# Mixture-of-experts stage behind an alignment: later gates, four homes for Gelu's results, low rows moved between engines, a bias block in four pieces

**Profile.** The page is one execution under the profiler, slowest core; times in us unless marked ns, Lnnn a source line. Parts: engine busy times, 40 slices in busy tenths (PEclk is TensorE's granted clock), DMA queues, the critical chain, the costliest instruction groups (busy, mean ns, idle before and its releaser), DMA issues.

```text
span 251.6 us, 5292 instructions
## 1 busy us (share of the span) xinstructions
PE 160.9 (64%) x1239; PEld 106.2 (42%) x1240; DVE 178.5 (71%) x940; ACT 135.8 (54%) x335; POOL 98.1 (39%) x164
## 2 busy tenths in 40 slices
PE   1495007999800001465744999668799999999990
PEld 0241003343300000364321333257799999987640
DVE  2854499999994682588779985279388888883056
ACT  4535003999100402348996769448388888882031
POOL 8700004000000002401187787887286766677020
PEclk9999655999975555555559799999799999999998
DMA  6102589913403000000112441251423232110635
GB/s 186 46 1 84 88 95 341 333 49 56 90 3 72 28 0 0 4 3 0 43 53 84 159 140 53 81 142 48 137 73 94 76 93 76 34 42 26 196 142 167
DMA packets 34355, 21.62 MB, mean 86 GB/s; under 512 B 15055, under 2 KB 30377, under 8 KB 34325
## 3 DMA queue, kind: packets, MB, share of 16 engines
q1 hardware_dynamic: 31078, 15.71, 24.5%
q0 software_dynamic: 2272, 4.24, 5.1%
q10 hardware_dynamic: 975, 1.33, 1.5%
HBM read 12.10 MB, written 8.57 MB: 82 GB/s over the span
## 4 chain that ended last, share of the span: by engine, by line
PE 35%; DVE 31%; POOL 11%; issue 8%; DMA 6%; ACT 6%; DVEq 1%; SPq 1%; ACTq 0%
POOL sorted_dram L763 10%; PE bank L1152 7%; PE bank L1153 6%; PE bank L1154 6%; DVE arena_b L1366 6%; DVE arena_c L1357 5%; DVE arena_f L1361 4%; DVE arena_c L1358 3%; PE bank L1108 2%; DVE arena_f L1368 2%; PE bank L1049 2%; PE bank L1051 2%; ACT x_sb L911 2%; PE bank L1085 2%; PE bank L1289 1%
## 5 line engine op out<-in xcount | busy, mean ns | idle before, releaser
L802 POOL DMA_INDIRECT expert_dram<-arena_d,arena_f x39 | 40.2, 1031 | 19.8 <-PE bank L1215 10.3
L985 ACT ACTIVATE arena_f<-bank,up_bias 128x256 f32<-128x256 f32 (+1 forms) x92 | 33.1, 447 | 2.7 <-PE bank L1154 1.3
L1152 PE MATMUL bank<-arena_a,up_hi 128*128 128x256 f16 (+2 forms) x108 | 30.6, 289 | 3.2 <-ACT x L900 2.2
L1154 PE MATMUL bank<-arena_a,up_lo 128*128 128x256 f16 (+2 forms) x108 | 30.5, 288 | 0.0
L1153 PE MATMUL bank<-arena_a,up_hi 128*128 128x256 f16 (+2 forms) x108 | 30.3, 286 | 0.0
L1152 PE MATMUL bank<-down_hi,arena_d 128*128 x156 | 29.4, 224 | 0.7 <-DVE arena_g L1678 0.6
L1678 DVE TENSOR_TENSOR arena_g<-arena_f,arena_d 128x512 f16<-128x512 f32 (+1 forms) x46 | 28.3, 615 | 1.6
L1154 PE MATMUL bank<-down_hi,arena_g 128*128 x156 | 28.8, 224 | 0.0
L1153 PE MATMUL bank<-down_lo,arena_d 128*128 x156 | 28.8, 224 | 0.0
L742 POOL COPY met_at<-arena_b 32x3 f16 (+1 forms) x26 | 4.0, 181 | 60.0 <-DVE arena_b L1426 55.5
L1085 PE MATMUL bank<-arena_b,minus_one 128*128 (+1 forms) x26 | 3.9, 184 | 35.2 <-issue 35.2
(11 more groups left out here) (291 smaller groups left out, 437.7 us busy)
## 6 DMA issues: line engine op xcount, KB each, us to landing
arena_f<-sorted_dram SPq DMA_DIRECT2D x16, 130.0 KB, 2.2
arena_d<-in_L_ffn_up_w SPq DMA_DIRECT2D x6, 256.0 KB, 5.6
arena_d<-in_L_ffn_down_w SPq DMA_DIRECT2D x5, 256.0 KB, 5.7
sorted_dram<-padding SPq DMA_DIRECT2D x9, 130.0 KB, 2.6
x_sb<-in_x SPq DMA_DIRECT2D x4, 256.0 KB, 4.5
arena_c<-row_and_place SPq DMA_DIRECT2D x4, 256.0 KB, 2.8
arena_b<-expert_dram SPq DMA_DIRECT2D x4, 256.0 KB, 4.7
arena_c<-expert_dram ACTq DMA_DIRECT2D x4, 256.0 KB, 5.7
```

The source lines that it names most:

```text
L802: pool.indirect_dma_start(out=expert_dram.ap(), in_=y_row[:, j % Y_SLOTS, n, :], in_offset=None, out_offset=bass.IndirectOffsetOnAxis(ap=p ...
L985: last = act.activation(hid[:, k, m, cols], banks[UP_BANK + HALVES * k + m][:, cols], ACT.Gelu, bias=bias, scale=1.0 / WSCALE)
L1152: pe.matmul(o, a_hi, b_hi, start=start, stop=False)
L1154: return pe.matmul(o, a_lo, b_hi, start=False, stop=stop)
```

**Timings so far.**

- time, median of 3: 252.22 us (252.14 to 252.54)
- the profiled execution's own time: 253.38 us
- its span: 251.6 us
- busy TensorE (matmul) / VectorE / ScalarE / GpSimd: 160.9 / 178.5 / 135.8 / 98.1 us
- mean granted TensorE clock: 0.826

**Task.**

```python
def _L0_ffn_ref(x, gate_w, bias, up_w, up_b, down_w, down_b, sw_up, sb_up, sw_down, sb_down):
    ...
    scores = jax.nn.sigmoid(xf @ gate_w + bias)
    top_scores, top_idx = jax.lax.top_k(scores, K)
    top_scores = top_scores / (jnp.sum(top_scores, axis=-1, keepdims=True) + 1e-06)
    w = jnp.zeros((T, E), dtype=xf.dtype).at[jnp.arange(T)[:, None], top_idx].add(top_scores)
    up = jnp.einsum('th,ehi->tei', xf, up_w) + up_b
    hact = jax.nn.gelu(up, approximate=False)
    eo = jnp.einsum('tei,eih->teh', hact, down_w) + down_b
    combined = jnp.einsum('teh,te->th', eo * 0.1, w)
    shared = (jax.nn.gelu(xf @ sw_up + sb_up, approximate=False) @ sw_down + sb_down) * 0.1
    out = (shared + combined).reshape(b, s, h)
    out = out / (jnp.max(jnp.abs(out), axis=-1, keepdims=True) + 1e-06)
    return out
...
x = x + _L0_xattn_ref(ctx_1024, _layernorm(x, axis=-1))
x = x + _L0_ffn_ref(_layernorm(x, axis=-1), ...)
```

**Modification.** Four things. The gates (16 columns of weights for the down biases) are made by VectorE after the ninth piece of the shared stage and turned by TensorE before the last two batches of down products, and ScalarE copies them out behind the second-to-last batch's result; before, all three stood within the first batch. Gelu's results have four homes in place of two, and ScalarE keeps a batch's down result at another place in its order. VectorE makes the low rows of batches 2 and 3, each with one subtraction, in place of GpSimd for batch 3; those of batch 2 move behind the first two pieces of the shared stage. The block that spreads the biases over all tiles before the first expert tile becomes four blocks of one batch each, behind expert tiles 12, 15, 18 and 20.

```diff
--- before.py
+++ after.py
@@ -80,6 +80,8 @@
 HALF_TURNS = 64
 BY_PARTS = EXPERT_TILES - 2
 LOADED = 8
+G_HOMES = 4
+BIASES_AFTER = 12, 15, 18, 20
 WSCALE = 256.0
 OUT_SCALE = 0.1
 
@@ -272,7 +274,11 @@
         x_row, at = within(arena_f, B * S, (ROW_HOMES, PARTS * (H + 2)))
         x_row = x_row.rearrange("p k (n d) -> p k n d", n=PARTS)
         hid_lo, at = within(arena_g, 0, (SLOTS, HALVES, I * PARTS // HALVES), F16)
-        shared_g, at = within(arena_g, at, (2, S))
+        shared_g = []
+        for n in range(G_HOMES - 1):
+            home, at = within(arena_g, at, (S,))
+            shared_g.append(home)
+        shared_g.append(within(arena_c, TILES * (H + 2), (S,))[0])
         shared_lo = []
         for b in range(B - 1):
             half, at = within(arena_g, at, (NCH, S), F16)
@@ -490,9 +496,6 @@
         def casts_by_act(n):
             return sum(not cast_by_dve(k) for k in range(n + 1))
 
-        def low_after(b):
-            return 1 + HALVES * (b if b < BY_DVE else b - 1)
-
         def parts(j):
             return 1 if j in HALF_AT else PARTS
 
@@ -603,10 +606,10 @@
             sp.wait_ge(ffn_const_ready, 1)
             pad(slice(PAD_ROW, PAD_ROW + ET))
             for b in range(B):
-                if b == BY_DVE:
-                    sp.wait_ge(row_lo_by_dve, 1)
+                if b < BY_DVE:
+                    sp.wait_ge(row_lo_by_pool, 1 + HALVES * b)
                 else:
-                    sp.wait_ge(row_lo_by_pool, low_after(b))
+                    sp.wait_ge(row_lo_by_dve, b - BY_DVE + 1)
                 sp.dma_start(row_and_place2[:, batch_tiles(b), 0:H], row_and_place[:, batch_tiles(b), 0:H]
                              ).then_inc(second_in[b], 16)
                 if b == EARLY_BATCHES - 1:
@@ -757,8 +760,8 @@
                 for t in range(t0, t1):
                     if k and t % TPB == 0:
                         pool.wait_ge(second_in[t // TPB], 16)
-                    elif t >= TPB and t % TPB == 0 and t // TPB != BY_DVE:
-                        pool.wait_ge(row_lo_by_pool, low_after(t // TPB))
+                    elif TPB <= t < BY_DVE * TPB and t % PARTS == 0:
+                        pool.wait_ge(row_lo_by_pool, (t - TPB) // PARTS + 2)
                     src = row_and_place2 if k else row_and_place
                     pool.indirect_dma_start(
                         out=sorted_dram.ap(), in_=src[:, t, :], in_offset=None,
@@ -783,8 +786,7 @@
             scatter(0, 2 * TPB, 3 * TPB, early_scattered)
             pool.wait_ge(slots_ready, TOP + 2)
             scatter(1, TPB, 3 * TPB, early_scattered)
-            low_rows(3 * TPB)
-            low_rows(3 * TPB + PARTS)
+            pool.wait_ge(row_lo_by_dve, 2)
             for k in range(TOP):
                 scatter(k, EARLY_BATCHES * TPB, TILES, late_scattered)
 
@@ -955,20 +957,20 @@
                 for n in range(B * NCH):
                     act.wait_ge(s_up_done, n + 1)
                     b, c = n // NCH, n % NCH
-                    if n >= 2:
-                        act.wait_ge(s_hid_ready, n - 1)
-                    act.activation(shared_g[:, n % 2, :], banks[S_UP_BANKS[n % len(S_UP_BANKS)]][:], ACT.Gelu,
+                    if n >= G_HOMES:
+                        act.wait_ge(s_hid_ready, n - G_HOMES + 1)
+                    act.activation(shared_g[n % G_HOMES], banks[S_UP_BANKS[n % len(S_UP_BANKS)]][:], ACT.Gelu,
                                    bias=up_bias[:, E, n % NCH:n % NCH + 1], scale=1.0 / WSCALE).then_inc(s_gelu_done, 1)
                     if not cast_by_dve(n):
                         act.wait_ge(s_gelu_done, n + 1)
-                        act.activation(shared_hi[b][:, c, :], shared_g[:, n % 2, :], ACT.Copy).then_inc(s_hi_ready, 1)
-                    if n == NCH - 1:
+                        act.activation(shared_hi[b][:, c, :], shared_g[n % G_HOMES], ACT.Copy).then_inc(s_hi_ready, 1)
+                    if n == 3 * NCH:
+                        keep_down(0)
+                for b in range(1, B):
+                    keep_down(b)
+                    if b == B - 2:
                         act.wait_ge(gatesT_in_psum, 1)
                         act.activation(gatesT[:], banks[GATES_BANK][:, 0:TILES * E], ACT.Copy).then_inc(gatesT_ready, 1)
-                    if n % NCH == NCH - 1 and n >= 3 * NCH - 1:
-                        keep_down(n // NCH - 2)
-                for b in range(B - 2, B):
-                    keep_down(b)
 
             def keep_turned(j, k):
                 act.wait_ge(xT_in_psum, j + 1)
@@ -1183,10 +1185,6 @@
                             shared_up(b, c)
                             if b == 0 and c == 1:
                                 count_rows(1)
-                    if b == 0:
-                        pe.wait_ge(gates_ready, 1)
-                        pe.transpose(banks[GATES_BANK][:, 0:TILES * E], gates[:].rearrange("p n e -> p (n e)"), ident[:]
-                                     ).then_inc(gatesT_in_psum, 1)
                     if b >= 2:
                         shared_down(b - 2)
                     if b == 2:
@@ -1196,6 +1194,9 @@
                                   ).then_inc(columns_step, 1)
                     if b == B:
                         load_columns()
+                        pe.wait_ge(gates_ready, 1)
+                        pe.transpose(banks[GATES_BANK][:, 0:TILES * E], gates[:].rearrange("p n e -> p (n e)"), ident[:]
+                                     ).then_inc(gatesT_in_psum, 1)
 
             column_reg = [pe.alloc_register(f"column{r}") for r in range(EXPERT_TILES)]
 
@@ -1261,6 +1262,7 @@
                         mm.then_inc(y_done, 1)
 
             shared()
+            pe.wait_ge(gatesT_ready, 1)
             for j in range(SLOTS):
                 turn(j, j)
             for j in range(EXPERT_TILES + SLOTS):
@@ -1274,8 +1276,7 @@
                     turn(j + SLOTS, j % SLOTS)
 
             pe.wait_ge(gelu_done, EXPERT_TILES * HALVES)
-            pe.wait_ge(gatesT_ready, 1)
-            pe.wait_ge(bias_spread, 1)
+            pe.wait_ge(bias_spread, B)
             for b in range(B):
                 if b < B - 1:
                     pe.matmul(banks[b][:], gatesT[:], bias_of_tile[:, b * S:(b + 1) * S], start=True, stop=False)
@@ -1590,26 +1591,25 @@
                 b, c = n // NCH, n % NCH
                 if cast_by_dve(n):
                     dve.wait_ge(s_gelu_done, n + 1)
-                    dve.tensor_copy(shared_hi[b][:, c, :], shared_g[:, n % 2, :]).then_inc(s_hi_by_dve, 1)
+                    dve.tensor_copy(shared_hi[b][:, c, :], shared_g[n % G_HOMES]).then_inc(s_hi_by_dve, 1)
                     dve.wait_ge(s_hi_by_dve, n // 3)
                 else:
                     dve.wait_ge(s_hi_ready, casts_by_act(n))
-                dve.tensor_tensor(shared_lo[b][:, c, :], shared_g[:, n % 2, :], shared_hi[b][:, c, :], ALU.subtract
+                dve.tensor_tensor(shared_lo[b][:, c, :], shared_g[n % G_HOMES], shared_hi[b][:, c, :], ALU.subtract
                                   ).then_inc(s_hid_ready, 1)
+
+            def low_rows(b):
+                dve.wait_ge(row_hi_ready, b + 1)
+                dve.tensor_tensor(row_lo[:, batch_tiles(b)], y2[:, batch_tiles(b), :], row_hi[:, batch_tiles(b)],
+                                  ALU.subtract).then_inc(row_lo_by_dve, 1)
 
             def all_of(v):
                 return v[:].rearrange("p e i -> p (e i)")
 
-            dve.wait_ge(row_hi_ready, BY_DVE + 1)
-            dve.tensor_tensor(row_lo[:, batch_tiles(BY_DVE)], y2[:, batch_tiles(BY_DVE), :],
-                              row_hi[:, batch_tiles(BY_DVE)], ALU.subtract).then_inc(row_lo_by_dve, 1)
             dve.wait_ge(slots_ready, TOP * len(ROUTED))
             shared_half(0)
             shared_half(1)
-            for k in range(TOP):
-                routed(dve.scalar_tensor_tensor(part[:, k], pick[:, k], WSCALE, per_tile(weight[k]),
-                                                ALU.mult, ALU.mult))
-            dve.tensor_tensor(gates[:], part[:, 0], part[:, 1], ALU.add).then_inc(gates_ready, 1)
+            low_rows(BY_DVE)
             shared_half(2)
             early_end = running[1][:, :, EARLY_BATCHES * TPB - TPB - 1]
             early_rows = first_row[:, 1]
@@ -1660,7 +1660,12 @@
             dve.tensor_copy(column_row[:], banks[COLUMNS_BANK][0:1, 0:EXPERT_TILES]).then_inc(columns_step, 1)
             dve.tensor_scalar(bias_row[:], banks[COLUMNS_BANK][0:1, 0:EXPERT_TILES], 1.0 / P, None, ALU.mult
                               ).then_inc(columns_step, 1)
+            low_rows(BY_DVE + 1)
             shared_half(8)
+            for k in range(TOP):
+                routed(dve.scalar_tensor_tensor(part[:, k], pick[:, k], WSCALE, per_tile(weight[k]),
+                                                ALU.mult, ALU.mult))
+            dve.tensor_tensor(gates[:], part[:, 0], part[:, 1], ALU.add).then_inc(gates_ready, 1)
             for n in range(9, B * NCH):
```

(12 more changed lines are left out.)

**Estimate beforehand.** GpSimd's scatters, which the loads await, and TensorE's work meet at the experts' loop; from the sixth tile TensorE is busy without pause. Gains of 0.2 + 1.7 = 1.9 us gave 250.4 us, range 249.0 to 252.4.

**After the run.** New time over old: 0.9949, so faster.

The changed kernel took 250.86 us (median of 20, 250.01 to 252.99) against 252.22 us (median of 20 beside it): ratio 0.9949, 95% interval 0.993 to 0.9969. That is 1.3 us less, between 0.8 and 1.8. All ratios here are to executions of the kernel before that ran beside them (medians 252.22, 251.50 and 251.72 us), and they leave out executions in the slow state, more than 1.5% above the fastest of their kernel, among them one of 12 with the shared stage's part alone (256.15 us, the execution that its trace shows) and one of 6 with the low rows alone (252.31 us).

What follows compares the result with a forecast made beforehand.

Steps and rivals of the forecast that it cites:

- The late scatters end 2.65 us sooner in sum, so the sixth tile is ready, TensorE waits for nothing there and keeps its clock: Start of the experts' loop: sixth tile ready at about 174.8 instead of 177.44, before TensorE arrives at 177.2.
- The split of the 1.9 us: TensorE at and behind the sixth tile: 0.2 us plus 1.7 us that the slow clock (0.62) had cost there.
- The early scatters come 0.7 us later, so the first load does too: GpSimd's scatters: VectorE's large subtractions follow more closely, one more behind the first scatter adding 0.7 us to all later ones.
- The bias block out of the way frees 1.6 us of the late scatters, and its pieces fall into idle time: Late scatters: moving the 2.28 us block ends about 1.6 us of waiting; four pieces fit VectorE's idle time behind half tiles.
- The shorter shared stage only waits longer for the first load: TensorE before the first tile: the 4.07 us wait for the gates goes, but only lengthens the wait for the load.
- The longer idle time costs 1.0 us by the slow clock: TensorE's first tiles: longer idling may bring the slow clock there, an estimated 1.0 us, so the sixth tile starts at 177.2.
- On the other side, VectorE's row of subtractions may hold GpSimd: Early scatters: up to four VectorE halves in one block, first load 3 us late, 253.5 us; slower given 0.14.

**Why the prediction held in time and missed in its parts.**

The measured gain, 1.3 us of a forecast 1.9, is what is left of one large gain after a loss. The main cause of the gain is that VectorE makes the low rows of batches 2 and 3 at the places of the change. That alone, in the kernel before, took the time from 251.72 to 247.71 us, ratio 0.9842 (0.9789 to 0.9896), about 4 us. In its trace, counted from the step that gives the router's places, the early scatters end 0.71 us sooner, the first load is issued 1.87 us sooner and the first tile turned 1.82 us sooner, and the sixth tile, the first that needs the late scatters, is not waited for. Batches 2 and 3 were not tried apart. The shared stage's part, late gates and four homes, gives back about 0.5%: without it the low rows and bias pieces stood at 0.9895, with it at 0.9949, and that part alone made the kernel slower (1.0054, interval 1.002 to 1.0089). Beside the low rows the bias pieces gave no gain that the times show.

- "The late scatters end 2.65 us sooner in sum, so the sixth tile is ready, TensorE waits for nothing there and keeps its clock": this held. They ended 3.03 us sooner, the wait of 1.94 us is gone, and the clock from 176 to 182 is 1.00. The split of the 1.9 us missed: 0.2 was to come by the sixth turn and 1.7 behind it by the clock. In the two traces, counted from the router's places, the sixth turn comes 1.44 us earlier, and 1.28 more is won up to the bias matmuls behind the last tile. These 2.72 us are more than the 1.3 of the times, as the trace of before is of a longer execution than its median and that of after of a shorter one.
- "The early scatters come 0.7 us later, so the first load does too": the first half held in size, 0.66 us, but by another way. The forecast added a subtraction behind the first scatter, which took 2.60 us before; that one now took 1.47, as batch 2's low rows no longer stand ahead of it. The second took 1.47 in place of 1.03, the ninth 2.32 in place of 0.96. The second half missed. The first load was issued 0.50 us earlier. Before, SyncE stood at the copy of batch 3's rows, which had to wait for GpSimd's low rows (copy at 160.75, first load at 162.23, 3.3 us behind the last early scatter); after, it is 2.1 us. The forecast counted GpSimd's 1.75 us only against the late scatters, and did not see that SyncE's order of issue puts them ahead of the first load as well.
- "The bias block out of the way frees 1.6 us of the late scatters, and its pieces fall into idle time": the scatter behind the block did fall from 2.54 to 0.96 us; the step failed in what that is worth. In the kernel with the low rows alone the block stood in its old place, held a late scatter for 1.90 us, and the sixth tile still was not waited for; that wait had room once the low rows were gone. With batch 3's low rows left on GpSimd the pieces did pay: in the changed kernel so altered they took the time from 252.84 to 251.87 us (ratios to the kernel before 1.0054 and 0.9991). So the low rows and the pieces remove the same wait, and the forecast added them up. The pieces were also not free: VectorE's busy time rose from 7.91 to 9.69 us of 10 in the middle of the loop, and from the sixth turn to the bias matmuls the five kernels with the pieces took 50.51 to 50.61 us, the one with the low rows alone 50.11. The times say 0.9895 with them and 0.9842 without; these intervals just overlap, and 1.5 of the 2.2 us between the two traces arose before the router's places, where nothing was changed, so that the pieces cost more than the 0.4 to 0.5 us of the loop is not shown.
- "The shorter shared stage only waits longer for the first load": in the changed kernel the stage ends 3.7 us earlier, TensorE's wait ahead of the first tile grew from 2.01 to 5.50 us, and the first turn moved 0.23 us. That the earlier end wins nothing held; that waiting is all it costs did not, as the part's loss shows.
- "The longer idle time costs 1.0 us by the slow clock", a size with no measurement behind it: the clock fell, to 0.66 from 164 to 170, but the term came out smaller. From the first to the sixth turn it took 11.83 us, against 11.60 with a full clock in the kernel with the low rows and bias pieces, and 11.10 with a full clock in the kernel before up to where it began to wait: 0.2 to 0.7 us. With a full clock TensorE was busy only 4.66 us of the 6 in that stretch, so the slower work filled pauses. With batch 3's low rows put back on GpSimd the clock was 0.50 for all of that stretch and it took 12.92 us, so the term can reach its size. Twenty matmuls whose results nobody reads, put into the idle time, moved neither the time (0.9942) nor, for good, the clock (0.72).
- "On the other side, VectorE's row of subtractions may hold GpSimd": this was named as a risk, a first load 3 us late and 253.5 us, and a smaller form of it is what the shared stage's part costs in the changed kernel, about 1.4 us. VectorE works off its subtractions with fewer pauses: in the kernel with the low rows and bias pieces it waited 0.61, 0.41 and 0.51 us around batch 3's low rows, in the changed kernel from 144 to 152 it shows no wait. The second scatter took 1.47 us against 1.08, the ninth 2.32 and the tenth 1.48, where there only the eleventh was long, 1.89, and the early scatters ended 1.37 us later. With two more subtractions in that row, of 1.2 us, the scatter took 3.54 us, the first turn came 1.06 us later, and the time rose to 251.89 us, ratio 1.0004.

That the time came out near the forecast is thus in part luck. In the traces TensorE came to the sixth tile 1.2 us earlier than forecast, 0.9 by the first turn and 0.3 by the clock's term; behind it the clock gave back the 1.7 us (51.80 us from there to the bias matmuls before, 50.11 with the low rows alone), and the pieces, whose cost the forecast put at nothing, took 0.4 of them away again (50.52).

What stays open: whether the late gates or the four homes make VectorE's row so dense, which was not tried one by one; by which way the shared stage's part costs time when it stands alone, where the first turn moved by only 0.20 us in its one trace; and what decides when the clock falls.

The Trainium skill, "SBUF — State Buffer", section "Who interferes with whom", says that a VectorE instruction with two inputs in SBUF contends with a GpSimd instruction that reads SBUF, and also that a `tensor_tensor` was not seen to stall a DMA. The runs here agree with the first where a row held a scatter, and for these indirect scatters not with the second: 2.32 us became 3.54 when 1.2 us of `tensor_tensor` were added. The measurement decides. But not each such row held one: a scatter under two `tensor_tensor` from 151.38 to 152.72 in the changed kernel took 0.96 us.

**What to carry to other kernels.**

When a piece of work moves off an engine, ask also which queue waits for it in its order of issue: here 1.75 us of subtractions stood ahead of a copy, and so ahead of every load behind it. Two changes that remove the same wait do not add up: the bias pieces paid 1.0 us where the low rows stayed on GpSimd, and nothing that the times show beside them. A stage that ends earlier is worth nothing while what comes next waits for another engine, and if its denser work contends with that engine, it costs; find the engine that releases the next stage and look for large VectorE operations in its time. Measure each part of a bundled change alone: one part here gained 4.0 us (2.6 to 5.3), the bundle 1.3 (0.8 to 1.8); in the traces, from the router's places to the bias matmuls, it was 4.96 and 2.72.

**What the runs showed of the hardware.**

- Some indirect scatters of GpSimd that began under a row of VectorE's `tensor_tensor` ended about 1 us behind the row: 0.96 us alone, 2.32 under a row of 1.3 us, 3.54 under one of 2.5 us. Others did not: in the changed kernel one that began under three `tensor_tensor` at 149.61 took 1.48 us and ended before the last of them, and one under two at 151.40 took 0.96. What tells them apart was not tried.
- TensorE's clock fell to half its speed in the first tiles of the changed kernel, with 5.50 us of idle time ahead (0.50 from 163.20 to 167.50, 0.66 from 164 to 170), and also with TensorE at work up to about 1 us before them (0.72 from 164 to 170); with the shared stage as before it did not fall there (1.00). In the kernel before, waits of 2.01 and 1.21 us ahead of the first two tiles left it at 1.00, and the wait of 1.94 us at the sixth tile was followed by 0.62. The Trainium skill, "TensorE: Matmul & The Clock Gate", section "HAM oscillation — how this bites in real kernels", says that a wait for a DMA can lower the clock and let the next tile start slow; the 5.50 us agree, the filled gap shows that the last long wait is not the whole of it.
